# Six router normalisations on GpSimd, their own share on ScalarE and GpSimd, in the last group of a decoder layer

## The diff under test

In the last group GpSimd normalises rows 0 to 5 into xn3 (rows 6 and 7 stay on VectorE). The own share of these rows was one VectorE instruction a row, multiply and add; it becomes a scaling of xn3 in place on ScalarE and an addition into X on GpSimd. ScalarE scales rows 0 to 2 after it has copied their turned weights, and rows 3 to 5 after the last batch's router exponentials. VectorE's finishing of rows 0 to 5 waits for GpSimd's addition.

```diff
--- before.py
+++ after.py
@@ -211,6 +211,7 @@
         rwT_ps, rwT_ready, lg_ps, ffn_step = sem("rwT_ps"), sem("rwT_ready"), sem("lg_ps"), sem("ffn_step")
         lsh_ready, wd_ready = sem("lsh_ready"), sem("wd_ready")
         lex_done, wdT_ps, wdT_ready = sem("lex_done"), sem("wdT_ps"), sem("wdT_ready")
+        wsum_ready, own_scaled, own_added = sem("wsum_ready"), sem("own_scaled"), sem("own_added")
         mix_ps, fin_ready = sem("mix_ps"), sem("fin_ready")
 
 
@@ -475,6 +476,19 @@
                 if m >= 3:
                     split_low(0, 0, GH + m - 3)
 
+            def norm_rows(k):
+
+                pool.wait_ge(rstd_done, 4 + k + 1)
+                for b in range(*BATCHES[k]):
+                    nc.gpsimd.tensor_scalar(xn3[:, b, :], row(X, b), row(mean_var, b)[:, 0:1], rstd[:, b:b + 1],
+                                            ALU.subtract, ALU.mult).then_inc(xn3_ready, 1)
+
+            def add_own(k):
+
+                for b in range(*BATCHES[k]):
+                    pool.wait_ge(own_scaled, b + 1)
+                    nc.gpsimd.tensor_tensor(X[:, b, :], X[:, b, :], xn3[:, b, :], ALU.add).then_inc(own_added, 1)
+
             def group(g, i, last):
                 for b in range(NB):
                     n = CROSS0 + g * NU + b
@@ -498,6 +512,13 @@
                         pool.wait_ge(rest_zero, 1)
                         nc.gpsimd.memset(eb[NE:P, :], 0.0).then_inc(rest_zero, 1)
                         pool.wait_ge(rest_zero, 2)
+                    if last and b == 3:
+                        norm_rows(0)
+                    if last and b == 6:
+                        norm_rows(1)
+                    if last and b == 7:
+                        add_own(0)
+                        add_own(1)
 
             for g2 in range(NG // 2 - 1):
                 for i in range(2):
@@ -719,6 +740,13 @@
                 act.wait_ge(lsh_ready, k + 1)
                 nc.scalar.activation(lex[:, a:z, :], lsh[:, a:z, :], ACT.Exp).then_inc(lex_done, 1)
 
+            def scale_own(k):
+
+                act.wait_ge(wsum_ready, k + 1)
+                for b in range(*BATCHES[k]):
+                    nc.scalar.activation(xn3[:, b, :], xn3[:, b, :], ACT.Copy, scale=wsum[:, b:b + 1])\
+                        .then_inc(own_scaled, 1)
+
             def copy_weights(k):
                 a, z = BATCHES[k]
                 act.wait_ge(wdT_ps, k + 1)
@@ -757,6 +785,7 @@
                         copy_rows(1)
                         router_exponentials(1)
                         copy_weights(0)
+                        scale_own(0)
 
             for g2 in range(NG // 2 - 1):
                 for i in range(2):
@@ -769,6 +798,7 @@
             copy_rows(2)
             copy_weights(1)
             router_exponentials(2)
+            scale_own(1)
             copy_weights(2)
 
 
@@ -1038,8 +1068,9 @@
             def norm_rows(k):
 
                 invert_spread(4 + k, *BATCHES[k])
-                for b in range(*BATCHES[k]):
-                    normed(xn3[:, b, :], b).then_inc(xn3_ready, 1)
+                if k == 2:
+                    for b in range(*BATCHES[k]):
+                        normed(xn3[:, b, :], b).then_inc(xn3_ready, 1)
 
             def route_logits(k):
 
@@ -1077,19 +1108,14 @@
                 nc.vector.scalar_tensor_tensor(out=wd[:, a:z], in0=cut[:, a:z], scalar=0.0, in1=lsc[:, a:z],
                                                op0=ALU.is_lt, op1=ALU.mult).then_inc(wd_ready, 1)
                 dve.wait_ge(wd_ready, k + 1)
-                step(nc.vector.tensor_reduce(wsum[:, a:z], wd[:, a:z], AX.X, ALU.add))
-
-            def add_own(k):
-
-                for b in range(*BATCHES[k]):
-                    last = nc.vector.scalar_tensor_tensor(out=X[:, b, :], in0=xn3[:, b, :], scalar=wsum[:, b:b + 1],
-                                                          in1=X[:, b, :], op0=ALU.mult, op1=ALU.add)
-                step(last)
+                nc.vector.tensor_reduce(wsum[:, a:z], wd[:, a:z], AX.X, ALU.add).then_inc(wsum_ready, 1)
+                dve.wait_ge(wsum_ready, k + 1)
 
             def finish(k):
                 for b in range(*BATCHES[k]):
                     dve.wait_ge(mix_ps, b + 1)
                     if k < 2:
+                        dve.wait_ge(own_added, b + 1)
                         nc.vector.tensor_tensor(X[:, b, :], bank[MIX_BANK[b]][:], X[:, b, :], ALU.add)\
                             .then_inc(fin_ready, 1)
                     else:
@@ -1139,8 +1165,6 @@
                         dve.wait_ge(ffn_in, 48)
                         route_logits(0)
                         route_scores(0)
-                    if last and b == 7:
-                        add_own(0)
                     if last and b == 6:
                         route_top(0)
                         norm_rows(1)
@@ -1159,7 +1183,6 @@
             last_output(NB - 1)
             norm_rows(2)
             route_top(1)
-            add_own(1)
             finish(0)
             route_logits(2)
             route_scores(2)
```

## The program it belongs to

```python
x = x + self_attention(layernorm(x))
x = x + cross_attention(layernorm(x), ctx_4096, mask)     # 32 heads, 8 key/value groups
flat = layernorm(x)
scores = softmax(flat @ router_weight.T + router_bias)    # 64 experts
topk_w, topk_idx = top_k(scores, 8)
w_sum = topk_w.sum(-1)
out = x + flat * w_sum + w_dense @ expert_bias            # w_dense holds topk_w
```

## The kernel as it stood

| | kernel before |
|---|---|
| median of 3 runs | 853.41 us (852.83 to 853.52) |
| profiled execution, its own time | 853.82 us |
| span of the profiled execution | 851.9 us |
| TensorE busy | 793.5 us (93%) |
| VectorE busy | 573.5 us (67%) |
| ScalarE busy | 433.4 us (51%) |
| GpSimd busy | 393.7 us (46%) |

### Its profile

How to read it: one execution, slowest core, us unless ns; L and a number is a source line. 1 busy time by engine, 2 the same in 40 slices (tenths; PEclk the granted TensorE clock), 3 DMA queues, 4 the chain that set the end, 5 groups by cost and what they waited for, 6 DMA issues and landing times.

```text
span 851.9 us, 14722 instructions
## 1 busy us (share of the span) xinstructions
PE 793.5 (93%) x4440; PEld 633.5 (74%) x4440; DVE 573.5 (67%) x2002; ACT 433.4 (51%) x1451; POOL 393.7 (46%) x438
## 2 busy tenths in 40 slices
PE   4599999999999988799999999999999999999987
PEld 3476676867667665688888888888888888888773
DVE  5856565656546555767667777776776676777787
ACT  3665656666565595344444444444444444444642
POOL 5644443444444353655445555455554454554210
PEclk9599999999999999999999999999999999999999
DMA  9722102010110105030211211211211212100002
GB/s 306 186 59 63 50 15 63 1 63 26 38 63 1 50 1 172 28 110 26 88 38 38 87 38 29 85 38 38 87 38 34 79 38 87 37 13 11 5 1 99
DMA packets 49373, 49.63 MB, mean 58 GB/s; under 512 B 2672, under 2 KB 37632, under 8 KB 49296
## 3 DMA queue, kind: packets, MB, share of 16 engines
q1 hardware_dynamic: 48784, 47.56, 18.2%
q0 software_dynamic: 512, 1.14, 0.4%
HBM read 38.20 MB, written 10.49 MB: 57 GB/s over the span
## 4 chain that ended last, share of the span: by engine, by line
PE 82%; DVE 8%; ACT 3%; issue 3%; POOL 2%; DMA 1%; SPq 1%; DVEq 0%; ACTq 0%
PE bank L1191 12%; PE bank L1193 12%; PE bank L1192 11%; PE bank L1477 7%; PE bank L1473 7%; PE bank L1474 7%; PE bank L1413 6%; PE bank L1199 6%; PE bank L1330 3%; PE bank L1315 2%; DVE kTz_l L886 2%; PE bank L1179 2%; PE bank L1506 2%; PE bank L1504 2%; PE bank L1503 2%
## 5 line engine op out<-in xcount | busy, mean ns | idle before, releaser
L394 POOL TENSOR_TENSOR probs<-exps,rsums 128x256 f32<-128x256 f32 x256 | 162.1, 645 | 182.6 <-DVE rsums L819 178.4
L535 ACT ACTIVATE exps<-neg_scores,neg_max 128x128 f32<-128x128 f32 x512 | 199.2, 393 | 17.3 <-DVE neg_max L811 16.4
L732 ACT CAST pT_h<-bank 128x512 fp32r<-128x512 f32 x64 | 37.4, 585 | 137.1 <-PE bank L1199 137.1
L1191 PE MATMUL bank<-xn2T_l,wq_h 128*128 128x512 f32 x256 | 105.1, 411 | 1.5 <-DVE X L895 0.8
L1473 PE MATMUL bank<-wo_l,oT_h 128*128 128x512 f32 x256 | 100.4, 392 | 0.3 <-issue 0.3
L1193 PE MATMUL bank<-xn2T_h,wq_l 128*128 128x512 f32 x256 | 100.1, 391 | 0.0
L1192 PE MATMUL bank<-xn2T_h,wq_h 128*128 128x512 f32 x256 | 99.9, 390 | 0.0
L1474 PE MATMUL bank<-wo_h,oT_h 128*128 128x512 f32 x256 | 99.7, 389 | 0.0
L535 ACT ACTIVATION_READ_ACCUMULATOR exps<-neg_scores,neg_max 128x1 f32 x512 | 97.3, 190 | 0.0
L819 DVE RECIPROCAL rsums<-sums 128x2 f32<-128x2 f32 x256 | 35.5, 160 | 91.3 <-ACT exps L535 89.1
L736 ACT CAST oT_h<-bank 128x512 fp32r<-128x512 f32 x64 | 37.7, 589 | 114.3 <-PE bank L1506 114.3
(11 more groups left out here) (174 smaller groups left out, 1753.3 us busy)
## 6 DMA issues: line engine op xcount, KB each, us to landing
ring<-in_L_xattn_Wq SPq DMA_DIRECT2D x32, 256.0 KB, 2.8
ring<-in_L_xattn_Wo SPq DMA_DIRECT2D x32, 256.0 KB, 2.6
k_cross<-kxT SPq DMA_DIRECT2D x8, 512.0 KB, 3.2
v_cross<-vx SPq DMA_DIRECT2D x8, 512.0 KB, 2.6
k_g<-k_cross SPq DMA_DIRECT2D x8, 512.0 KB, 4.1
v_in<-v_cross SPq DMA_DIRECT2D x8, 512.0 KB, 5.6
X<-in_x SPq DMA_DIRECT2D x8, 256.0 KB, 8.4
cx<-in_ctx SPq DMA_DIRECT2D x8, 256.0 KB, 2.8
```

The source lines that it names most:

```text
L394: nc.gpsimd.tensor_tensor(probs[:, i, h], exps[:, i, h], rsums[:, i, h].unsqueeze(2).to_broadcast([P, UH // 2, P]), ALU.mult)\
L535: last = nc.scalar.activation(exps[:, i, h, :], neg_scores[:, i, h, :], ACT.Exp, bias=neg_max[:, i, h:h + 1], scale=-1.0, accum_out=sums[: ...
L1191: nc.tensor.matmul(ps, a_h, b_l, start=(first and t == 0), stop=False)
```

## Measured

Slower: a run takes 1.3% more time than it did.

Five runs of the changed kernel took 864.18 to 866.97 us, median 864.51 us, against 852.83 to 854.78 us, median 853.52 us, of the kernel before. The ratio is 1.013 (95% interval 1.0115 to 1.0146), so about +11.1 us.

The account below looks back on a forecast made before the run. TensorE and VectorE were to bound the tail in turn, from the last group's fourth row on. The terms -0.5 + 0.2 + 0.9 = +0.6 us took 853.4 to 854.0 us, range 852.7 to 856.4 us.

Parts of the forecast that it names:

- A normalisation on GpSimd was to take 0.8 to 1.3 us: Last group's tail: one GpSimd pass over a 128x512 row, one tensor input, estimated at 0.8 to 1.3 us against 1.31 us adds.
- TensorE's work behind a gap was to go at its old pace: Last group's tail: taken silently for TensorE's instructions after its waits; the forecast gave it no term and no size.
- Rows 0 to 2 were to change nothing: Last group, first batch: TensorE waits for pT_h; row 2 is there by 806.4, its transposes at 806.70 stand; change about zero.
- Rows 3 to 5 were to gain 0.5 us: Last group, second batch: VectorE's 1.46 us before pT_l go, row 5's transposes wait for GpSimd; gain 0 to 1.0 us, likely 0.5.
- The strongest other way named: Rival in the tail: GpSimd normalises at 2 us a row, rows 2 and 5 come 1.8 and 2 us late; kernel 857.5 us.
- The scaling was to delay the last rows by 1.6 us and the dropped own share to give 2.08 us back: After the group: ScalarE's scaling delays rows 6 and 7, VectorE's dropped own shares offset it; -0.1 to +0.7 us, likely +0.2.
- Three GpSimd additions were to push the end out by 0.9 us: Kernel's end, own share of rows 3 to 5: GpSimd's adds end at 848.1, finishing at 850.3 instead of 849.34; cost 0.9 us.

## Review

### Why the prediction was wrong

**The main cause.** GpSimd needs 2.07 us for one normalisation of 128x512 (tensor_scalar with two operations), where VectorE needs 0.49 us. TensorE's transposes wait for three of them in a row, twice. That makes them 2.1 us late at rows 0 to 2 and 2.5 to 2.9 us at rows 3 to 5. Around these gaps TensorE's granted clock falls from 1.00 to 0.50 (2.4 to 1.2 GHz) and stays there for some 7 us and 14 us of the work behind them. With the gaps filled by unused multiplications the clock held and the changed kernel was 0.52% slower than the one before instead of 1.30%: about 6.7 us of the 11.1 us are the clock. The other 4.4 us (2.7 to 6.1 us by the interval; 5.6 us in the profiled stages) are the waits for the normalisations and about 1 us for the own share's new way. The fall at rows 0 to 2 (1.8 of the 6.7 us) began just ahead of the first gap that GpSimd makes, behind a wait that the kernel before has too and that was filled as well; that at rows 3 to 5 (4.9 us) began inside such a gap. With GpSimd's pass shortened from 2.07 to 1.01 us (a subtraction alone, without the multiplication) and all else as changed, the kernel takes as long as before, ratio 0.9997 (0.9985 to 1.0009).

**A normalisation on GpSimd was to take 0.8 to 1.3 us.** This step failed first. It was an estimate from additions of two tensors (1.31 us), with the argument that one tensor operand less must be quicker. The subtraction of a broadcast mean was indeed quicker, at 1.01 us; the whole normalisation, with a second operation and two scalars per partition, took 2.07 us, and which of these makes the length is not shown. In the changed kernel it did not come from VectorE using the memory at the same time: three passes took 6.19 us at 800.94 and 6.18 us at 825.10, the last of them while VectorE stood. The GPSIMD Engine Reference of the Trainium skill (4.1 Engine selection) calls operations with one input on this engine roughly line-rate; the 2.07 us here disagree, and the measurement decides.

**TensorE's work behind a gap was to go at its old pace.** This step, which the forecast took without a term of its own, failed too and cost more. The 24 logits instructions of rows 3 to 5 took 5.22 us instead of 2.79 us, and the stage with them and the last attention output 9.93 us instead of 5.45 us; with the gaps filled it was 5.45 us again. TensorE: Matmul & The Clock Gate of the Trainium skill (Part 1) has the two levels and says that activity is what releases the throttle; the filled gaps agree. It also calls the moment at which the clock rises variable from run to run. For the fall these profiles show the like: in that of the kernel with only the normalisations moved the clock held at rows 0 to 2, in that of the changed kernel it fell.

**Rows 0 to 2 were to change nothing, since TensorE waits there for ScalarE's copy of the attention weights (`pT_h`) and the transposes of the third row stand.** Wrong by +3.97 us in the profiled execution. `pT_h` came 0.26 us behind VectorE's end (804.21 against 803.95 us), and three passes of at most 1.3 us would have ended at 806.4 us, ahead of the third row's transposes at 806.70 us. Three passes of 2.07 us overran them (807.19 us in an execution that was 1.62 us ahead, so 2.1 us late). With only the normalisations moved, in an execution whose clock held, the stage was 2.13 us longer, which is this wait alone.

**Rows 3 to 5 were to gain 0.5 us, since VectorE comes to `pT_l`, the low part of the same weights, sooner.** The mechanism is there and was outweighed. With the short GpSimd pass the stage became 0.70 us shorter (3.84 us against 4.54 us). With the real one it became 2.89 us longer.

**The strongest other way named was 2 us a row and 857.5 us.** The price of a row was met, 2.07 us, and rows 0 to 2 were late by 2.1 us where it said 1.8 us. (Its own terms, 1.8 and 2 us on top of 854.0 us, add up to 857.8 us.) It still named 7 us too little, because it had no term for the clock.

**The scaling was to delay the last rows by 1.6 us and the dropped own share to give 2.08 us back, +0.2 us in all.** The sum was right, +0.15 us from the turning of the weights to `lg`. The scaling itself took 1.94 us and the last rows' spread came 1.85 us later, and the 2.08 us of own shares, gone from VectorE ahead of `lg`, took that up.

**Three GpSimd additions were to push the end out by 0.9 us.** Right: 0.84 us, 7.87 us against 7.03 us. With the own share alone moved the kernel is 1.2 us slower (ratio 1.0014, 1.0002 to 1.0026). Here VectorE has to wait for ScalarE's scaling and then for three additions that come one after the other. The timeline of the changed kernel:

```profile
853.36 1.93 ACT L747 ACTIVATE xn<-xn,wsum 128x512 f32<-128x512 f32 x3
...
856.81 0.69 DVE L1119 TENSOR_TENSOR X<-bank,X 128x512 f32<-128x512 f32 x1 [0.18 <-POOL X L490]
858.03 0.69 DVE L1119 TENSOR_TENSOR X<-bank,X 128x512 f32<-128x512 f32 x1 [0.53 <-POOL X L490]
858.64 1.40 DVE L1123 SCALAR_TENSOR_TENSOR X<-xn,wsum,bank 128x512 f32<-128x512 f32 x2
```

VectorE waits 0.18 and 0.53 us for GpSimd, and the last two rows end at 860.04 us.

**The range.** 852.7 to 856.4 us had room for a somewhat longer pass, none for 2.07 us and none for the clock.

### What to carry to other kernels

Before work moves to a slower engine, measure that very instruction there, with its operations and scalars: an addition of two tensors is no measure for it. Where TensorE waits for the result, price a gap as a wait and also as a clock at half for the work behind it, which may come or not: here it cost more than the waits. Look at the granted clock of several runs of the kernel as it stands, for it may fall there already. An engine's saved busy time is worth nothing where another one sets the end. If a late operand can't be avoided, multiplications that fill the gap without exceeding it bring the clock's part back, here 6.7 of 11.1 us; filling that was longer than the gap (12 multiplications instead of 6) made the kernel 1.4% slower than before.

### What the runs showed of the hardware

A pass of GpSimd can hold up VectorE even in a tiny instruction. In the changed kernel, in VectorE's timeline:

```profile
844.11 1.07 DVE L820 COPY mean_var<-one_row 128x2 f32<-128x2 f32 x1
...
847.03 1.31 DVE L831 TENSOR_SCALAR xn<-X,mean_var,rstd 128x512 f32<-128x512 f32 x2
```

The copy of two numbers a partition took 1.07 us instead of 0.17 us and ended at 845.18 us, just behind GpSimd's first addition (from 843.88 us, 1.27 us); the two normalisations behind it took 1.31 us instead of 1.00 us, and GpSimd's third addition ended at 847.59 us. With the own share on VectorE they took 1.00 us. SBUF — State Buffer of the Trainium skill (Who interferes with whom) describes a port pair that VectorE, in its faster modes, and GpSimd hold in turns for a whole instruction. The copy beside the addition agrees, and so does one in the kernel whose GpSimd pass is a bare subtraction (0.56 us from 823.64 us, ended with GpSimd's third pass). Beside GpSimd's normalisations it does not: the same copy took 0.17 us at 805.75 us, in the middle of a pass, and 0.37 us at 827.57 us. The copy's delay cost nothing, since ScalarE had the scaling and a table load to do until 846.34 us.

One fp32 multiplication of 128x128 takes 0.22 us at the full clock (12 in 2.67 us), twice a transpose of the same size (four in 0.44 us, 837.39 to 837.83 us in the kernel with the longer filling). And the clock does not fall at a gap in every execution: it held at rows 0 to 2 in one profile and fell in another, and it fell once also with VectorE's normalisations, at gaps that the kernel before has too.
